# One transformer block over a generated kernel: the value projection made in row tiles during the generation, queries and keys of batch i+1 all in iteration i

## The diff under test

- The values of all batches are made in the generation. Once a step's 8 channels are stored, their 8 x 16 rows (8 channels by 16 batches) are loaded from `k_dram` as one tile of 128 rows; they get their layernorm, are split into fp16 halves, transposed by DMA and multiplied by the value weights, three steps later on TensorE. The halves of the values go to `vh_dram` and `vl_dram`, the halves of the normalised rows to `x_dram`. Of the 16 row tiles, 13 are multiplied within the steps and three between the generation and the loop.
- In the loop the values of a batch are loaded, and its normalised rows are transposed by DMA out of `x_dram`. The layernorm ahead of the attention and the split of its rows leave the loop.
- Both halves of the queries and keys of batch i+1 are made in iteration i. The feed-forward for batch i-2 moves from wave 0 to waves 3 and 4, the output projection to waves 4 to 6.
- In the generation every step adds its two factor tables on VectorE (9 of 16 did), so each step has 16 fp32 products. The order of the weights is values, keys, queries; ScalarE scales a weight tile in place before it makes the high half, and GpSimd makes the low half only. The input x comes in quarters.

```diff
-    k_dram = nc.dram_tensor("k_dram", (NB * NA, H, P), F32, kind="Internal").ap()
...
+    k_dram = nc.dram_tensor("k_dram", (H, NB * NA, P), F32, kind="Internal").ap()
+    x_dram = nc.dram_tensor("x_dram", (H, NB, 2 * L), F16, kind="Internal").ap()
+    vh_dram = nc.dram_tensor("vh_dram", (H, NB, HEADS * (HD + 1)), F16, kind="Internal").ap()
+    vl_dram = nc.dram_tensor("vl_dram", (H, NB, L), F16, kind="Internal").ap()
...
+        def load_rows(sp, n, rows_):
+            for parity in k_stored:
+                sp.wait_ge(parity, 16 * (n + 1))
+            if n == 0:
+                sp.wait_ge(abs_rdy, 2 * NA)
+            if n != LAST_ROWS:
+                need(sp, x_low, n)
+            src = k_dram.rearrange("h (c a) s -> (h c) (a s)", a=NA)
+            sp.dma_start(rows_, src[P * n:P * n + P]).then_inc(rows_loaded, 16)
+        def turn_rows(sp, n, turned, halves):
+            sp.wait_ge(x_low, n + 1)
+            if n == 0:
+                sp.wait_ge(abs_rdy, 2 * NA)
+            elif n == LAST_ROWS:
+                sp.wait_ge(v_full, 2 * (n - 1))
+            elif n != NEXT_LAST:
+                sp.wait_ge(v_full, 2 * n)
+            sp.dma_start_transpose(turned.rearrange("p r k t -> p (r k) t"), halves).then_inc(rows_turned[n % 2], 16)
+        def store_rows(sp, n, halves):
+            sp.wait_ge(x_low, n + 1)
+            sp.dma_start(x_dram.rearrange("h c n -> (h c) n")[P * n:P * n + P], halves).then_inc(x_stored, 16)
+        def store_values(sp, n):
+            sp.wait_ge(v_high, 2 * (n + 1))
+            sp.wait_ge(v_low, 2 * (n + 1))
+            sp.dma_start(vh_dram.rearrange("h c n -> (h c) n")[P * n:P * n + P], vh[:].rearrange("p j d -> p (j d)")).then_inc(v_stored, 16)
+            sp.dma_start(vl_dram.rearrange("h c n -> (h c) n")[P * n:P * n + P], vl[:].rearrange("p j d -> p (j d)")).then_inc(v_stored, 16)
+        def half_statistics(dve, n, which, src, hf):
+            last = dve.bn_stats(st[:, which, 6 * hf:6 * hf + 6], hs_(src, hf))
+            if hf:
+                last.then_inc((sum1, sum2)[which], 1)
+                dve.wait_ge((sum1, sum2)[which], n + 1)
+                dve.bn_aggr(st[:, which, 12:14], st[:, which, 0:12]).then_inc(stats_rdy[which], 1)
+        def normed(dve, n, which, dst, src):
+            dve.wait_ge(root_rdy[which], n + 1)
+            return dve.tensor_scalar(dst, src, st[:, which, 12:13], st[:, which, 19:20], ALU.subtract, ALU.mult)
+        def rows_statistics(dve, n, rows_):
+            dve.wait_ge(rows_loaded, 16 * (n + 1))
+            for hf in range(2):
+                half_statistics(dve, n, 0, rows_, hf)
+        def rows_normed(dve, n, rows_):
+            normed(dve, n, 0, rows_, rows_).then_inc(x_rdy, 1)
+        roots = [0]
+        def inverse_root(pool, n, which):
+            pool.wait_ge(stats_rdy[which], n + 1)
+            variance, root, half, poly = (st[:, which, c:c + 1] for c in (13, 16, 17, 18))
+            shrink, top = ((minus_xhalf, x3halves), (minus_half, three_halves))[which]
+            todo = ((variance, variance, eps, ALU.add), (root, variance, minus_half, ALU.pow),
+                    (half, variance, shrink, ALU.mult), (poly, root, root, ALU.mult),
+                    (poly, poly, half, ALU.mult), (poly, poly, top, ALU.add))
+            for step in todo:
+                pool.tensor_tensor(*step).then_inc(pch, 1)
+                roots[0] += 1
+                pool.wait_ge(pch, roots[0])
+            pool.tensor_tensor(st[:, which, 19:20], root, poly, ALU.mult).then_inc(root_rdy[which], 1)
...
+        def rows_high(act, n, rows_, halves):
+            act.wait_ge(x_rdy, n + 1)
+            if n == 0:
+                act.wait_ge(abs_rdy, 2 * NA)
+            elif n != LAST_ROWS:
+                act.wait_ge(x_stored, 16 * n)
+                act.wait_ge(rows_turned[(n - 1) % 2], 16 * ((n - 1) // 2 + 1))
+            act.activation(halves[:, 0:L], rows_, ACT.Copy).then_inc(x_high, 1)
+        def rows_low(pool, n, rows_, halves):
+            pool.wait_ge(x_high, n + 1)
+            pool.tensor_tensor(halves[:, L:2 * L], rows_, halves[:, 0:L], ALU.subtract).then_inc(x_low, 1)
+        def values_high(act, n, hf):
+            act.wait_ge(v_full, 2 * n + hf + 1)
+            need(act, v_stored, 32 * n)
+            act.activation(vh[:, 16 * hf:16 * hf + 16, 0:HD], pj[:, hf].rearrange("p (j d) -> p j d", d=HD), ACT.Copy,
+                           scale=V_SHIFT / X_SCALE).then_inc(v_high, 1)
+        def values_low(dve, n, hf):
+            dve.wait_ge(v_high, 2 * n + hf + 1)
+            hh = slice(16 * hf, 16 * hf + 16)
+            dve.scalar_tensor_tensor(out=vl[:, hh], in0=pj[:, hf].rearrange("p (j d) -> p j d", d=HD), scalar=V_SHIFT / X_SCALE,
+                                     in1=vh[:, hh, 0:HD], op0=ALU.mult, op1=ALU.subtract).then_inc(v_low, 1)
+        def product(pe, m, hf, bank, high, low, full, ks=range(NA)):
+            for k in ks:
+                for n, (a, part) in enumerate(((high, 0), (high, 1), (low, 0))):
+                    last = pe.matmul(pj[:, bank], a(k), wt[:, m, k, hf, part], start=(k, n) == (0, 0), stop=(k, n) == (NA - 1, 2))
+            if NA - 1 in ks:
+                last.then_inc(full, 1)
+        def values(pe, n, turned, hf):
+            pe.wait_ge(rows_turned[n % 2], 16 * (n // 2 + 1))
+            if n == 0 and hf == 0:
+                pe.wait_ge(tile_low, NA)
+                pe.wait_ge(scale_rdy, 2)
+            need(pe, v_low, 2 * (n - 1) + hf + 1)
+            product(pe, V, hf, hf, lambda k: turned[:, 0, k], lambda k: turned[:, 1, k], v_full)
...
+                for q in range(NCH):
+                    if q >= 2:
+                        turn_rows(sp, q - 2, xt[:], xs_rows)
+                        store_rows(sp, q - 2, xs_rows)
+                    if q >= 1:
+                        load_rows(sp, q - 1, kl[:])
+                    group_stored(2 * q)
+                    if q >= 3:
+                        store_values(sp, q - 3)
+                    group_stored(2 * q + 1)
+                    if q == 0:
+                        out_tile(NA - 1)
+                    if q in (CP, 2 * CP):
+                        x_quarter(q // CP + 1)
...
+                for q in range(NCH):
+                    tiles = HALVES_AT.get(q, ())
+                    if q >= 2:
+                        inverse_root(pool, q - 2, 0)
+                        lows(tiles[:1])
+                        rows_low(pool, q - 2, kl[:], xs_rows)
+                        lows(tiles[1:])
+                    else:
+                        lows(tiles)
...
+                    if q >= 2:
+                        rows_statistics(dve, q - 2, kl[:])
+                    for f, part, kind in ((fa, 0, U), (fb, 1, W)):
+                        if f is fb:
                             dve.wait_ge(pq_rdy, q + 1)
                             dve.wait_ge(rs_rdy, q + 1)
                             tt(mags[:, q % 2], mags[:, q % 2], mags2[:, q % 2], ALU.add).then_inc(sum_rdy, 1)
                         tt(f[:, q % 2], tq[:, kind].unsqueeze(2).to_broadcast([P, HC, NB, NA]),
-                           own[:, hs(q)].unsqueeze(3).to_broadcast([P, HC, NB, NA]), ALU.mult).then_inc(f1_rdy, 1)
-                    p = q // CP + 1
-                    if p < PARTS:
+                           xq[:, p % 2, part, within].unsqueeze(3).to_broadcast([P, HC, NB, NA]), ALU.mult).then_inc(f1_rdy, 1)
+                    if q >= 2:
+                        rows_normed(dve, q - 2, kl[:])
+                    if q >= 3:
+                        values_low(dve, q - 3, 0)
...
+                    if q >= 3:
+                        values_low(dve, q - 3, 1)
...
-                        act.activation(dst[:, :, 0], staged(j).rearrange("p (f n) -> p f n", f=2), ACT.Copy,
-                                       scale=scale_).then_inc(tile_high, 1)
+                        act.activation(staged(j), staged(j), ACT.Copy, scale=scale_).then_inc(tile_scaled, 1)
+                        act.wait_ge(tile_scaled, j + 1)
+                        act.activation(dst[:, :, 0], staged(j).rearrange("p (f n) -> p f n", f=2), ACT.Copy).then_inc(tile_high, 1)
...
-                        highs(step_tiles(q)[:1] if first else step_tiles(q)[1:])
+                    tiles, sums = HALVES_AT.get(q, ()), ABS_AT.get(q, ())
+                    highs(tiles[:1])
+                    if q == 3:
+                        act.wait_ge(ones_set, 1)
+                    if q >= 3:
+                        values_high(act, q - 3, 0)
+                    if q >= 2:
+                        rows_high(act, q - 2, kl[:], xs_rows)
+                    absolutes(sums[:1])
+                    if q >= 3:
+                        values_high(act, q - 3, 1)
+                    evacuate(2 * q)
+                    if q + 2 < NCH:
+                        copied(q + 2)
+                    evacuate(2 * q + 1)
+                    if q % CP == 0 and q // CP + 1 < PARTS:
```

(153 more changed lines are left out.)

732 lines of the change are left out of this document (282 added, 450 removed).

## What the kernel has to compute

```python
h = s4d_kernel(log_dt, x, B, inv_A_real, A_imag, 1024)     # out (16 batches, 128 channels, 1024)
#   V = exp(dtA[:, :, None] * arange(1024));  K = 2 * einsum('chn,hnl->chl', C, V).real
n = layernorm(h)                                           # over the 1024
#   attention over the 128 channels, 32 heads of 32, causal, rotary on queries and keys
xq, xk, xv = rotary(n @ wq.T), rotary(n @ wk.T), n @ wv.T
h = h + softmax(mask(xq xk^T / sqrt(32))) xv @ wo.T
n = layernorm(h)                                           # int8 feed-forward, rows quantised by their largest
h = h + (int8(n / s) @ w8) * s * wscale + bias
```

## Where the time went without the edit

| | |
|---|---|
| median of 3 runs | 1043.85 us (1043.84 to 1044.43) |
| profiled execution, own time | 1045.54 us |
| its span | 1043.7 us |
| PE busy in the span | 919.5 us (88%) |
| DVE busy | 721.3 us (69%) |
| POOL busy | 530.2 us (51%) |
| ACT busy | 465.1 us (45%) |
| DMA queue q1, share of 16 engines | 56.8% |

### Its profile

One profiled execution on the slowest core, in us unless ns is written; L12 is line 12 of the kernel. 1 busy time (PEld: TensorE's weight loads), 2 busy tenths in 40 slices (PEclk: granted clock), 3 DMA queues, 4 the chain that ended last, 5 costly groups with the idle time before them and its releaser, 6 DMA issues.

```text
span 1043.7 us, 19178 instructions
## 1 busy us (share of the span) xinstructions
PE 919.5 (88%) x7200; PEld 490.2 (47%) x7200; DVE 721.3 (69%) x1394; ACT 465.1 (45%) x1030; POOL 530.2 (51%) x554
## 2 busy tenths in 40 slices
PE   1666768395999999999999999999999999999985
PEld 0365758242444444444444444444444444444432
DVE  7999998235667666767666676757676767676565
ACT  7565454145544344444444445344454435444430
POOL 3198869734254444544544444454545445455341
PEclk9898888696999999999999999999999999999988
DMA  9611333448384857585667656565747475766551
GB/s 348 261 56 49 119 100 108 127 134 179 51 172 84 159 88 157 107 139 106 135 115 139 131 114 123 111 140 94 161 83 153 93 153 105 140 111 120 112 116 55
DMA packets 335563, 131.69 MB, mean 126 GB/s; under 512 B 289008, under 2 KB 323568, under 8 KB 335216
## 3 DMA queue, kind: packets, MB, share of 16 engines
q1 hardware_dynamic: 335472, 130.47, 56.8%
HBM read 42.35 MB, written 16.78 MB: 57 GB/s over the span
## 4 chain that ended last, share of the span: by engine, by line
PE 66%; DMA 5%; DVE 3%; POOL 2%; ACT 2%; issue 1%; SPq 1%; ACTq 0%; DVEq 0%
PE pj L1287 55%; PE pj L1354 5%; PE sc L1335 2%; DMA pt<-psp 2%; DMA ot<-osp 1%; POOL psp L881 1%; PE ops L1345 1%; PE ops L1347 1%; ACT pr L1213 1%; PE ops L1346 1%; DMA xt<-xs 1%; ACT psp L1217 1%; SPq L765 1%; DMA kt<-qs 1%; POOL st L873 0%
## 5 line engine op out<-in xcount | busy, mean ns | idle before, releaser
L1287 PE MATMUL pj<-wt,xt 128*128 128x512 f16 x2304 | 519.2, 382 | 19.7 <-DMA xt<-xs 19.1
L1287 PEld LDWEIGHTS pj<-wt,xt 128*128 128x128 f16 x2304 | 219.6, 98 | 277.1 <-DMA xt<-xs 14.9
L881 POOL TENSOR_TENSOR psp<-pr,psp 128x512 f16<-128x512 f32 x128 | 154.3, 1205 | 325.2 <-ACT psp L1217 325.2
L1213 ACT ACTIVATE pr<-sc,negmax 128x128 f32<-128x128 f32 x512 | 145.8, 369 | 294.2 <-DVE negmax L1054 294.2
L1287 PE MATMUL pj<-wt,ot 128*128 128x512 f16 x768 | 174.3, 384 | 1.7 <-DMA ot<-osp 1.7
L1050 DVE TENSOR_TENSOR sc<-sc,cst 128x512 f32<-128x512 f32 x128 | 88.0, 687 | 81.6 <-PE sc L1335 81.6
L1287 PEld LDWEIGHTS pj<-wt,ot 128*128 128x128 f16 x768 | 73.5, 99 | 88.1 <-issue 6.8
L588 PE MATMUL ps_k<-wf,fa 128*128 128x128 f32 x368 | 70.0, 300 | 42.3 <-DVE wt L331 42.3
L314 POOL TENSOR_SCALAR wt<-wt,wscl 128x1024 f32<-128x1024 f32 x24 | 74.8, 3116 | 44.9 <-ACT wt L517 44.7
L1052 DVE TENSOR_REDUCE negmax<-sc 128x4 f32<-128x512 f32 x128 | 88.5, 691 | 4.4
L1217 ACT ACTIVATE psp<-pr 128x512 f16<-128x512 f32 x128 | 80.6, 630 | 5.6 <-DMA pt<-psp 1.6
(11 more groups left out here) (153 smaller groups left out, 1257.6 us busy)
## 6 DMA issues: line engine op xcount, KB each, us to landing
k_dram<-kst SPq DMA_DIRECT2D x32, 256.0 KB, 2.0
kl<-k_dram SPq DMA_DIRECT2D x16, 512.0 KB, 4.3
hb<-k_dram SPq DMA_DIRECT2D x15, 512.0 KB, 4.6
out<-hb SPq DMA_DIRECT2D x15, 512.0 KB, 3.2
wt<-in_L_attn_wq SPq DMA_DIRECT2D x8, 512.0 KB, 7.2
wt<-in_L_attn_wk SPq DMA_DIRECT2D x8, 512.0 KB, 17.1
wt<-in_L_attn_wv SPq DMA_DIRECT2D x8, 512.0 KB, 15.9
kl<-in_L_attn_wo SPq DMA_DIRECT2D x8, 512.0 KB, 3.6
```

Of the source, the lines that this page charges most:

```text
L881: pool.tensor_tensor(out_, full, high, ALU.subtract).then_inc(done, 1)
L1213: last = act.activation(pr[:, g % 2, j], sc[:, w % 4, j], ACT.Exp, bias=negmax[:, w, j:j + 1])
L1287: last = pe.matmul(pj[:, bank], a(k), wt[:, m, k, hf, part], start=(k, n) == (0, 0), stop=(k, n) == (NA - 1, 2))
```

## Timing with the edit

Run time went up by 6.5%.

The change is slower: 1111.99 us median (1108.56 to 1114.63) against 1043.84 us (1042.39 to 1044.43), ratio 1.0653, interval 1.0622 to 1.0684. The executions of the changed kernel spread over 6 us and the profiled one is the shortest, so its stages give 63 where the medians give 68.

What follows compares the result with a forecast made beforehand. TensorE was taken to bound the main loop and, after the change, generation steps 3 to 15 in VectorE's place. 1043.85 - 156 (loop) + 107 (generation) + 15 (between the stages) = 1010 us, range 972 to 1050.

Steps and rivals of the forecast that it cites:

- TensorE would pace steps 3 to 15: Generation: a step's 16 products and 48 value matmuls need 16.8 us of TensorE, which then sets the pace instead of VectorE.
- The middle iterations: Loop, iterations 1 to 14: from 49.7 to 38.9 us each, 151 us gained before 14 us added back for waits.
- The allowance of 1 us for waits: Loop: 1 us an iteration, 14 us, added back because the same DMA traffic is pressed into less time.
- The first and the last iteration: Loop, iterations 0 and 15: held partly by softmax latency, they give about 19 us more.
- Steps 0 to 3: Start of the generation: three steps at 10 us each, part of 251 against 144 us.
- 17 us a step: Generation: thirteen steps at 17 us where a step took 9.0, part of the 107 us lost.
- the strongest way to be slower: Generation: one row buffer makes a ring; at 21 us a step, 52 us more, 1062 us; chance of slower 0.18.
- The price of an fp32 product: Generation: (70.0 + 67.8) / 368 = 0.375 us each, so 6.0 us for a step's 16 products.
- The way from step 15 to the first scores: Between generation and loop: three left-over row tiles of values, 32 us, less batch 0's 10.8 and hidden waits, 15 us lost.

## Afterwards

### Why the prediction was wrong

The forecast was 34 us faster, 1010 us; the kernel became 68 us slower. The main cause of the measured outcome: the value work went into a generation that has no room for it. Steps 3 to 15 went from 9.2 to 18.7 us each, and the generation and the way to the first scores grew by 169.1 us (forecast: 122), while the 16 iterations gave back 105.7 (forecast: 156).

The step that failed first is that TensorE would pace steps 3 to 15. A serial path, one row tile at a time through one buffer, paces them: with 42 of the 48 value matmuls of a step left out the twelve steps took 226.2 us instead of 224.0. TensorE's work lies close behind: with a second row buffer and a second buffer for the transposed rows they took 197.0 us, 16.4 a step, of which TensorE was busy for 14.9. So of the 9.4 us that a step lost, the path accounts for 2.2, and 7.2 were lost without it too.

The forecast missed by about 100 us, in four parts of like size: the start of the generation 22, steps 3 to 15 20, the middle iterations 31, the first and the last iteration 20; most of the rest lies on the way to the first scores.

Point by point, against the profiled executions:

- **The middle iterations: forecast 137 us won, measured 106.3.** The work that leaves was sized right: TensorE's busy time fell from 689.96 / 14 = 49.3 to 546.92 / 14 = 39.1 us an iteration (10.2 of the 10.8 forecast). The allowance of 1 us for waits was wrong; it is (588.37 - 546.92) / 14 = 3.0 us, three quarters of it for transposed probabilities. The forecast put its allowance down to the DMA traffic, and the DMA engines are busier, 0.76 against 0.64. The loads of the values are not the reason: without them the DMA share was 0.69 and the iteration 42.2 us against 42.0; the rest of the added traffic was not tested. Nor are VectorE's passes for the second layernorm the one cause: cut to 8 of 1024 columns, 41.9 us. Splitting and transposing the probabilities of wave 0 ahead of the keys took 8 us off the kernel and 5 us off these iterations, so the order of that wave counts; the rest of the wait moved to the next wave, and its cause stays open.
- **The first and the last iteration: forecast 19 us won, measured 0.6 lost.** In the last stretch TensorE has 12.4 us less to do (54.48 to 42.06) and the stretch is 3.6 us longer: what leaves TensorE is not what the stretch gets shorter by. TensorE's waits for transposed probabilities grew there from 5.1 to 18.7 us; why was not tested.
- **Steps 0 to 3: forecast 30 us, and 10.8 for the first row tile's value matmuls, which lie in this stretch; measured 63.1 (before: 26.7).** The forecast had no start-up. The row buffer is lent to the sums of the output weights, and the first load waited 18.1 us for it. VectorE takes the statistics of this tile ahead of the factor tables of step 2, so TensorE waited 17.1 us for those; then the first value matmuls waited 10.5 us for the split of the value weights. With the buffer free earlier the load went out 14.8 us sooner and the kernel took about 8 us less, since TensorE then waited 18.4 us for the split.
- **Steps 3 to 15: forecast 17 us a step, measured 18.7.** Near in size and wrong in kind. TensorE was named as the pace; it is busy for 188.66 / 12 = 15.7 us and waits 2.9. The ring of load, statistics, normalisation, split and next transposition was the strongest way to be slower, priced at 21 us a step and 1062 us; it was the case that occurred, though a ring alone does not make 1112 us. The load issued ahead of transposition and store brought 17.4 us a step and 1095.2 us; the second buffers brought 1093.8 us. So even a generation that TensorE nearly paces leaves the kernel 50 us slower than before.
- **The price of an fp32 product, 0.375 us, was too high.** It was the sum of the busy times of two groups that alternate on TensorE and overlap. The two groups in steps 3 to 15 of the changed kernel (busy, mean ns, idle), then the windows of their line as a whole, in the kernel before and in these steps:

```profile
L766 PE MATMUL ps_k<-wf,fa 128*128 128x128 f32 x189 | 36.6, 275 | 0.0
L766 PE MATMUL ps_k<-wf,wt 128*128 128x128 f32 x188 | 36.3, 275 | 0.0
```

```profile
0.00:262.00 262.00, 98.50 (x736) 96.15 (x736) 0.86 0.46 147
112.55:336.50 223.95, 44.86 (x377) 44.78 (x376) 0.92 0.51 144
```

The groups add up to 72.9 us where the line was busy for 44.9, so their times must not be added, and for such groups busy time divided by count is not what one costs. Before, the 368 products kept TensorE busy for 98.5 us, 0.27 each and not 0.375; in steps 3 to 15 it is 0.23. With 0.27 the forecast's own sum is 15.1 us a step and not 16.8: that its 17 lies near the measured 18.7 is in part luck.

- **The way from step 15 to the first scores: forecast 15 us lost, measured 19.6.** Near.

### What to carry to other kernels

Before work is moved into a stage with idle time on one engine, walk its whole path for one tile, with every buffer and every in-order queue that it passes, and compare that length as well as the engine's sum with the step: here 18.7 us of path and 15.7 us of TensorE met a step of 9.2. What leaves a stage that one engine fills is given back only as far as the other chains keep up: of 10.2 us that left TensorE in an iteration, 7.6 were won. A tile lent to another use at the start delays the first turn of a pipeline: freeing it earlier was worth about 8 us here. And the busy times of groups that alternate on one engine are not to be added.

### What the runs showed of the hardware

- A VectorE pass is held by GpSimd. The normalisation of a row tile (128x1024, fp32) took 0.80 us in the first four of the twelve steps and 2.44 in the last eight. In each of those eight a GpSimd split of a weight tile, 2.13 us, had begun 0.2 us earlier (272.63 against 272.87 us, for one); in the other four none was under way. The Trainium skill, "SBUF — State Buffer", section "SBUF: two separate sides", says that a GpSimd instruction and certain VectorE passes share one pair of ports, and that the one that starts first holds it to its end; the trace agrees, as the slow passes end about 0.55 us behind the split and not before its end. It puts 2.44 - 0.80 = 1.6 us into the ring: from one normalisation to the next are 17.6 to 18.2 us ahead of the first slow pass and 19.7 to 19.9 between the first seven of them.
- A short wait can cost more than itself, but need not. In the kernel whose second layernorm works on 8 of 1024 columns TensorE waited 1.84 us in one iteration; the granted clock behind it was 0.76 in the mean of 7 us, so in part at 1.2 GHz instead of 2.4, and a run of 21 projection matmuls took 6.38 us behind the wait, and one of 21 ahead of it 4.69. In the changed kernel itself 15 waits of 1.2 to 1.9 us in iterations 1 to 14 left the clock of the next 7 us at 1.00, and one of 4.24 us was followed by 0.76. Windows of the first case (stretch, length, busy us of PE, PEld, DVE, ACT, POOL, clock, DMA share, GB/s):

```profile
820.00:826.00 6.00, 6.00 (x40) 2.83 (x38) 4.32 (x14) 4.75 (x13) 2.27 (x2) 1.00 0.26 48
826.00:829.00 3.00, 1.16 (x17) 0.61 (x16) 2.62 (x6) 0.49 (x1) 2.95 (x3) 1.00 0.85 181
829.00:836.00 7.00, 7.00 (x37) 2.94 (x35) 3.36 (x8) 3.36 (x9) 2.13 (x3) 0.76 0.80 149
```

- The issue and the landing of the same store hang on what is issued around it. Before, the generation's result went out as 256 KB in pieces of 2 KB: 0.32 us of issue, 2.0 us to landing (medians). In the changed kernel the same 256 KB go in pieces of 512 bytes: 1.11 and 6.2 us. With these pieces, but the row tile's load issued ahead of transposition and store, it was 0.44 and 3.4 us. So the new layout alone does not explain the dearer stores; what it costs by itself no run shows.
